# Expert weights of rank 1 loaded ahead, gathers four slots ahead, two row tiles turned behind products

## The chip, the cores and the metric

The kernel runs on one core of a Trainium2 chip. The metric is the device time of one execution in microseconds, from the host's view of the device; the profile's span, from the first to the last instruction, is a little shorter.

## The reference, cut to what matters

Two layers over 16 x 256 tokens of 512 channels. The first layer adds a condition and a feed-forward net with ternary weights. The second, which the change touches, is a depthwise causal convolution followed by a mixture of 8 experts, of which each token takes two:

```python
z = conv(x1, taps)                               # (4096, 512), x1 is the first layer's result
logits = z @ Wr
w, sel = top_k(logits, 2); w = softmax(w)
out = x1
for e in range(8):
    out += gate[:, e] * (z @ We[e] + be[e])      # gate is 0 but for the two experts chosen
```

`We[e]` is 512 x 512 in float32 (1 MB), `be[e]` has 512 values and is kept spread over the 128 partitions (256 KB).

## The kernel before, in words

**Stages.** The first layer and the router fill the span up to about 440 us. Then 32 groups of convolution matmuls run on TensorE (line 2059), 16 for each half of the tokens; ScalarE copies each group out of PSUM (`evict`, line 1257) and the rows z, with two gate values behind each, go to a scratch in DRAM (`store_z`, line 383): for each half three stores, of groups 0 to 7, 8 to 11 and 12 to 15. For the second half SP issues the first store and ScalarE's queue the other two. Meanwhile VectorE sorts the tokens by expert: experts are ranked by their number of tokens (`PERM`), and each rank gets whole slots of 128 rows. `MT` is 71 slots in all.

**A slot m**, on each engine in program order (loops `slot`, and `gather` and `scatter` on POOL):

- POOL gathers the slot's 128 rows of z from DRAM (`gather`, line 971, 128 x 514 words) into one of `UZ` = 7 buffers `ZR`. Gathers 0 to 2 wait for a flag on whether rows of the second half are needed; gather 3 waits for all stores.
- TensorE turns the rows (four transposes, `turn_r`, line 2168) into one of two PSUM banks. ScalarE copies them rounded (`z_high`, `ZH`, line 1311), VectorE subtracts that from the bank (`z_low`, `ZL`, line 1811) and works out the gate (line 1814).
- TensorE multiplies: 12 matmuls (line 2186), of ZH with both halves of the expert's weights and of ZL with the high half. In slot m the order is: turn m+1, then products m. There is one exception, `m + 1 == LATE` (= 3): tile 3 is turned behind products 2, and ScalarE and VectorE copy it behind slot 2's result.
- VectorE adds the bias (line 1829), ScalarE scales by the gate (line 1322): this is result m, in one of `UN` = 4 buffers `YS`.
- POOL adds the result into the output in DRAM (`scatter`, line 980) once result m is ready and SP has given leave (`rows_free`).

**POOL's order** is written out in lines 983 to 988: `UZ - 1` = 6 gathers, and then for each m gather m+6 and scatter m. POOL executes in order, so what waits there holds up everything behind it.

**SP** (`rows_of`, line 706) reads for each slot from m = 4 on how many scatters must have landed, as tokens meet in two slots, waits for them and raises `rows_free`. The count is at least that of the scatters up to m-4, and of scatters 0 to 3 for m = 4 to 7. Four calls in eight it also issues one quarter of a later rank's weights, with the rank's bias ahead of the first quarter (lines 723 to 731; rank 2 in slots 5 to 8, rank 3 in 13 to 16, and so on).

**Weights.** `WRAW[r]` takes the loaded weights of rank r, ScalarE rounds them (`high`, line 1270), VectorE subtracts (`low`, line 1645). For rank 0 `high` stands behind the eviction of group 28 and `low` ahead of the slots' first VectorE work. Both kinds of load of a rank count on one semaphore, which `high` waits for. Rank 0's weights are loaded when the ranks are known (lines 692 to 694), ahead of the second half's first store; rank 1's in slot 1 (lines 717 to 722), once the convolution and the table are done, because their place lay under the convolution's operands. `where` gives each rank its place among eleven, and the biases `BEB` took the last of them. `STEP` holds the differences of successive places, from which the table of weight places is added up.

**Buffers by address.** Everything is placed by hand in SBUF; the convolution's operands (`BD`) lie over places that the slots later use.

## Time and profile before

| | |
|---|---|
| median of 3 runs (lowest to highest) | 787.55 us (786.84 to 788.85) |
| the profiled execution's own time | 787.93 us |
| its span | 786.2 us |
| TensorE matmul, busy share | 93% |
| VectorE, ScalarE, POOL busy share | 67%, 58%, 63% |
| mean granted TensorE clock | 0.964 |
| chain that ended last: TensorE | 79% of the span |
| of it the slots' products (line 2186) | 21% |
| loads of weights | 256 KB each, 32 in all, 5.7 us to landing |

Times in the rows are in microseconds from the span's start, unless marked ns. PE is TensorE's matmul side, PEld its weight loads, DVE VectorE, ACT ScalarE, POOL GpSimd, SP SyncE; a q behind the name means the engine's sequencer, which issues DMAs and waits. `[1.05 <-DMA ...]` says that the engine idled 1.05 us before the instruction and what ended the idle time. A landing is counted from the start of the issuing instruction. The slots fill the span from about 530 us to its end.

### The profile page before, as it was taken

The page shows a single profiled execution, that of the slowest core. Times are in us where ns is not written, and L with a number is a line of the kernel's source. Part 1 is how long each engine was busy: PE and PEld are TensorE (multiplying, and loading weights), DVE is VectorE, ACT ScalarE, POOL GpSimd, SP SyncE. Part 2 cuts the span into 40 slices and gives each one's busy share as a digit, 9 for nine tenths or more (in the row PEclk, how much of TensorE's full clock was granted, in tenths as well). Part 3 has the DMA queues.
Part 4 walks back from the last instruction along what each step waited for, and adds up shares of the span by engine and source line. Part 5 has one row for each costly group of instructions (what it writes and reads, how often), then busy time and mean ns, then how long its engine had stood idle before and what let it go on. Part 6 is the DMA issues. An engine that isn't in the chain of part 4 may idle for free.

```text
span 786.2 us, 13697 instructions
## 1 busy us (share of the span) xinstructions
PE 732.0 (93%) x3888; PEld 482.0 (61%) x3888; DVE 524.7 (67%) x787; ACT 457.1 (58%) x743; POOL 495.7 (63%) x761
## 2 busy tenths in 40 slices
PE   7288999999999999999999779997899999999994
PEld 3032455555555555655555469996687788778883
DVE  1799788888888888668876433695555555555452
ACT  2877878778778777477876411572443444344331
POOL 1385888777877877657762420004678888787883
PEclk9679999999999999899999987999999999999998
DMA  9997356778776667457767457587899989999983
GB/s 346 402 331 234 87 106 148 152 141 160 146 141 142 145 147 168 91 111 148 148 111 124 94 107 163 108 215 160 202 213 223 193 183 226 212 193 187 164 157 44
DMA packets 233259, 133.09 MB, mean 169 GB/s; under 512 B 181122, under 2 KB 197506, under 8 KB 232162
## 3 DMA queue, kind: packets, MB, share of 16 engines
q1 hardware_dynamic: 212658, 93.98, 49.8%
q0 software_dynamic: 15904, 35.48, 23.6%
q10 hardware_dynamic: 4624, 2.77, 1.7%
q8 instruction: 33, 0.54, 0.3%
q14 instruction: 40, 0.33, 0.1%
HBM read 75.49 MB, written 37.82 MB: 144 GB/s over the span
## 4 chain that ended last, share of the span: by engine, by line
PE 79%; DMA 5%; DVE 5%; SPq 3%; ACT 3%; issue 2%; POOL 2%; POOLq 0%; DVEq 0%; ACTq 0%
PE PS L2186 21%; PE PS L1972 14%; PE PS L1989 14%; PE PS L2002 13%; PE PS L2059 6%; PE PS L2026 3%; PE PS L2168 3%; SPq L564 2%; DMA stage<-in_w1T 2%; PE PS L2035 2%; PE PS L2017 2%; DMA X<-in_x 1%; DMA ZR<-z_scratch,IDG 1%; DVE W L1648 1%; ACT JUNKW L1002 1%
## 5 line engine op out<-in xcount | busy, mean ns | idle before, releaser
L2186 PE MATMUL PS<-W,ZH 128*128 x568 | 183.3, 404 | 3.8 <-DVE ZL L1811 3.7
L971 POOL DMA_INDIRECT ZR<-z_scratch,IDG x71 | 76.3, 1074 | 91.1 <-DVE IDG L1780 61.7
L1322 ACT ACTIVATE YS<-YS,SG 128x512 f32<-128x512 f32 x71 | 51.4, 724 | 141.3 <-DVE YS L1829 141.3
L980 POOL DMA_INDIRECT out_x<-YS,IDS x71 | 112.6, 1586 | 32.3 <-ACT YS L1322 13.9
L1989 PE MATMUL PS<-W,QyT 128*128 128x512 bf16 x512 | 123.6, 386 | 2.0 <-DVE W L1360 2.0
L1972 PE MATMUL PS<-W,QyT 128*128 128x512 bf16 x512 | 124.4, 387 | 1.0 <-ACT QyT L1071 0.5
L2186 PEld LDWEIGHTS PS<-W,ZH 128*128 128x128 f32 x568 | 102.6, 190 | 25.5 <-issue 7.3
L2002 PE MATMUL PS<-W,QT 128*128 128x512 bf16 x512 | 116.1, 380 | 0.0
L2186 PE MATMUL PS<-W,ZL 128*128 x284 | 112.2, 395 | 0.0
L1811 DVE TENSOR_TENSOR ZL<-PS,ZH 128x512 fp32r<-128x512 f32 x71 | 49.1, 692 | 87.0 <-ACT ZH L1311 87.0
L1099 ACT ACTIVATE SG<-PS,sm 128x1024 f32<-128x1024 f32 x64 | 71.3, 1114 | 60.1 <-PE PS L1972 59.5
L1482 DVE TENSOR_TENSOR H<-SG,PS 128x1024 f32<-128x1024 f32 x64 | 77.9, 1217 | 20.7 <-PE PS L1989 16.2
L1989 PEld LDWEIGHTS PS<-W,QyT 128*128 128x128 bf16 x512 | 50.5, 99 | 64.8 <-issue 7.6
L1972 PEld LDWEIGHTS PS<-W,QyT 128*128 128x128 bf16 x512 | 50.6, 100 | 59.0 <-issue 8.1
L2002 PEld LDWEIGHTS PS<-W,QT 128*128 128x128 bf16 x512 | 50.2, 98 | 54.6 <-issue 1.3
L1105 ACT CAST Qh<-Ih 128x1024 bf16<-128x1024 int16 x64 | 66.7, 1043 | 25.0 <-DVE Ih L1496 24.6
L1488 DVE TENSOR_REDUCE sm<-H 128x1 f32<-128x1024 f32 x64 | 78.0, 1218 | 1.8
L2059 PE MATMUL PS<-BD,XW 128*128 128x128 f32 x512 | 64.2, 288 | 7.1 <-DMA BD<-taps_scratch 7.0
L1113 ACT ACTIVATE SG<-H 128x1024 f32<-128x1024 f32 x64 | 67.8, 1060 | 0.0
L2059 PEld LDWEIGHTS PS<-BD,XW 128*128 128x128 f32 x512 | 62.5, 204 | 8.1 <-DMA BD<-taps_scratch 6.8
L1829 DVE TENSOR_TENSOR YS<-PS,BEB 128x512 f32<-128x512 f32 x71 | 48.9, 689 | 27.5 <-PE PS L2186 27.5
L2186 PEld LDWEIGHTS PS<-W,ZL 128*128 128x128 f32 x284 | 53.7, 189 | 11.8
(285 smaller groups left out, 1135.0 us busy)
## 6 DMA issues: line engine op xcount, KB each, us to landing
X<-in_x SPq DMA_DIRECT2D x8, 1024.0 KB, 7.3
out_x<-X SPq DMA_DIRECT2D x32, 256.0 KB, 2.5
WRAW<-in_We SPq DMA_DIRECT2D x32, 256.0 KB, 5.7
ST<-out_x SPq DMA_DIRECT2D x28, 256.0 KB, 3.9
XR<-in_x SPq DMA_DIRECT2D x24, 256.0 KB, 4.4
stage<-in_w1T SPq DMA_DIRECT2D x4, 1024.0 KB, 14.9
stage<-in_w2T SPq DMA_DIRECT2D x4, 1024.0 KB, 11.9
stage<-in_w3T SPq DMA_DIRECT2D x4, 1024.0 KB, 18.2
```

Source lines behind the costliest of these rows:

```text
L971: pool.indirect_dma_start(ZR[m % UZ][:, 0:ZW].bitcast(I32), None, z_d, bass.IndirectOffsetOnAxis(IDG[:, m:m + 1].bitcast(U32), 0)) \
L980: pool.indirect_dma_start(x1_d, bass.IndirectOffsetOnAxis(IDS[:, m:m + 1].bitcast(U32), 0), YS[m % UN][:], None, bounds_check=TOK - 1, oob ...
L1099: nc.scalar.activation(SG[c][:], GP.rearrange("p a c -> p (a c)"), ACT.Silu, scale=OG[n % 2]).then_inc(silu_done, 1)
L1105: nc.scalar.copy(Qh[:, half], Ih[:, half]).then_inc(qh_done, 1)
L1113: nc.scalar.activation(SG[c][:], H[n % 2][:, half], ACT.Square, scale=FF ** -0.5, accum_out=(HSB if c else HSA)[n % 2]).then_inc(hsq_done, 1)
L1482: nc.vector.tensor_tensor(H[n % 2][:, half], SG[c][:], UP[c].rearrange("p a c -> p (a c)"), ALU.mult) \
L1488: nc.vector.tensor_reduce(HMC[n % 2][:, c:c + 1], H[n % 2][:, half], AX.X, ALU.max, apply_absolute_value=True).then_inc(hmc_done, 1)
L1972: i = nc.tensor.matmul(GP[:, a, :], QyT[t][:, k, :], W12[:, k, o:o + CH], start=(k == 0), stop=(k == KD - 1))
L1989: i = nc.tensor.matmul(UP[c][:, a, :], QyT[t][:, k, :], W12[:, k, o:o + CH], start=(k == 0), stop=(k == KD - 1))
L2002: i = nc.tensor.matmul(DN, QT[t][:, k, :], W3[:, k, :], start=(k == 0), stop=(k == KF - 1))
L2059: x = nc.tensor.matmul(bank[r % 4][:, P * i:P * i + P], rows, BD[:, GI * g + i, :, 1 - part, :], start=(part == 0), stop=(part == 1))
L2186: x = nc.tensor.matmul(bank[i], zz[i % 2][:, k, :], W2[:, bass.ds(q, 1), part, k, :].rearrange("p o d -> p (o d)"), start=(k == 0 and n == ...
```

## The change

Four edits in one diff. Rank 1's weights get the last place, where the biases lay, and the biases go to place 5 (words 10 to 12 x 2048), which convolution operands hold until group 6 of the second half; SP issues rank 1's four loads right behind rank 0's, then the first store of the second half, then the two biases of these ranks, once group 6 is done. The later ranks' loads stay where they were, and two waits move to rank 2's. POOL issues 4 gathers ahead of the loop instead of 6, and in the loop gather m+4 ahead of scatter m. TensorE turns tile 2 behind products 1 as it did tile 3 behind products 2. ScalarE and VectorE copy tile 3 ahead of slot 2's result, as every other tile.

```diff
--- before.py
+++ after.py
@@ -214,14 +214,14 @@
 
         NEXP = KD * D
         NR = NT * E
-        where = [9, 5, 6, 7, 4, 0, 2, 1]
+        where = [9, 10, 6, 7, 4, 0, 2, 1]
         W2 = place("W2", 0, [P, 11, 2, KD, D], F32R)
         WRAW = [place(f"WRAW{e}", (2 * where[e] + 1) * NEXP, [P, KD, D]) for e in range(E)]
         assert 2 * where[0] * NEXP == a_h
         YS = [place(f"YS{i}", 6 * NEXP + D * i, [P, D]) for i in range(UN)]
         ZH = [place(f"ZH{i}", 6 * NEXP + D * (UN + i), [P, KD, P], F32R) for i in range(2)]
         ZL = [place(f"ZL{i}", 6 * NEXP + D * (UN + 2 + i), [P, KD, P], F32R) for i in range(2)]
-        BEB = place("BEB", 2 * (where[0] + 1) * NEXP, [P, E, D])
+        BEB = place("BEB", 10 * NEXP, [P, E, D])
         a = a_T + RING * D
         assert a == 2 * (where[3] + 1) * NEXP
         ZR = [place(f"ZR{i}", a + ZP * ((i + 2) % UZ), [P, ZP]) for i in range(UZ)]
@@ -432,13 +432,14 @@
                 entries, engines=[engine], min_val=least, max_val=most,
                 skip_runtime_bounds_check_because="VectorE has kept the table's entries within these bounds")[1]
 
+        def load_bias(queue, r, expert):
+
+            queue.dma_start(BEB[:, r, :], be[bass.ds(expert, 1), :].broadcast_to([P, D])).then_inc(w_in[1][r % (E // 2)], 16)
+
         def load_expert(queue, r, expert, k):
 
-            signal = w_in[1][r % (E // 2)]
-            if k == 0:
-                queue.dma_start(BEB[:, r, :], be[bass.ds(expert, 1), :].broadcast_to([P, D])).then_inc(signal, 16)
             rows = We[bass.ds(expert, 1), :, :].rearrange("o (j k a) d -> k (o a) j d", j=NJ, k=KD)
-            queue.dma_start(WRAW[r][:, k, :], rows[k]).then_inc(signal, 16)
+            queue.dma_start(WRAW[r][:, k, :], rows[k]).then_inc(w_in[1][r % (E // 2)], 16)
 
         def over_slots(slot, load=None):
 
@@ -689,12 +690,17 @@
             def expert_of(r):
                 return sp.value_load(PERM[0:1, r:r + 1], min_val=0, max_val=E - 1)
 
-            first = expert_of(0)
-            for k in range(KD):
-                load_expert(sp, 0, first, k)
+            largest = []
+            for r in range(2):
+                largest.append(expert_of(r))
+                for k in range(KD):
+                    load_expert(sp, r, largest[r], k)
             sp.sem_inc(z_out[1], 1)
             sp.wait_ge(z_done, NG + SPLIT[1])
             store_z(sp, 1, 0)
+            sp.wait_ge(conv_done, NG + 7)
+            for r in range(2):
+                load_bias(sp, r, largest[r])
             sp.wait_ge(slots_done, 2)
             halves = [sp.value_load(FLAG[0:1, m:m + 1], min_val=1, max_val=49) for m in range(LATE)]
             for half in halves:
@@ -714,20 +720,17 @@
                     for j, count in enumerate(counts):
                         sp.wait_ge(y_out[j], count)
                 sp.sem_inc(rows_free, 1)
-                if m == 1:
-                    sp.wait_ge(conv_done, 2 * NG)
-                    sp.wait_ge(tab_done, NK // CC)
-                    second = expert_of(1)
-                    for k in range(KD):
-                        load_expert(sp, 1, second, k)
                 r, k = (m + 11) // E, (m + 11) % E
                 if 2 <= r < E and k < KD:
                     if k == 0:
                         expert[0] = expert_of(r)
                         if r == 2:
+                            sp.wait_ge(conv_done, 2 * NG)
+                            sp.wait_ge(tab_done, NK // CC)
                             sp.wait_ge(z_out[1], 49)
                         if r >= E // 2:
                             sp.wait_ge(wh_done, r - E // 2 + 1)
+                        load_bias(sp, r, expert[0])
                     load_expert(sp, r, expert[0], k)
 
             over_slots(rows_of)
@@ -950,7 +953,7 @@
 
             pool.memset(STEP[:], 1.0).then_inc(route_p, 1)
             pool.wait_ge(route_p, 7)
-            pool.memset(STEP[:, 0:1], -4.0)
+            pool.memset(STEP[:, 1:2], -4.0)
             pool.memset(STEP[:, 3:4], -3.0)
             pool.memset(STEP[:, 4:5], -4.0)
             pool.memset(STEP[:, 5:6], 2.0)
@@ -980,11 +983,11 @@
                 pool.indirect_dma_start(x1_d, bass.IndirectOffsetOnAxis(IDS[:, m:m + 1].bitcast(U32), 0), YS[m % UN][:], None,
                                         bounds_check=TOK - 1, oob_is_err=False, compute_op=ALU.add).then_inc(y_out[m % UN], 16)
 
-            for m in range(UZ - 1):
+            for m in range(UN):
                 gather(m)
             for m in range(MT):
-                if m + UZ - 1 < MT:
-                    gather(m + UZ - 1)
+                if m + UN < MT:
+                    gather(m + UN)
                 scatter(m)
 
 
@@ -1313,15 +1316,13 @@
             z_high(0, 0)
 
             def slot(m, i, _):
-                if m + 1 < MT and m + 1 != LATE:
+                if m + 1 < MT:
                     z_high(m + 1, (i + 1) % UN)
                 if (m + 4) % E == 0 and m + 4 < E * E:
                     high((m + 4) // E)
                 act.wait_ge(bank_read, m + 1)
                 act.wait_ge(gate_done, m + 1)
                 nc.scalar.activation(YS[i][:], YS[i][:], ACT.Copy, scale=SG2[i][:]).then_inc(ys_done, 1)
-                if m + 1 == LATE:
-                    z_high(m + 1, (i + 1) % UN)
 
             over_slots(slot)
 
@@ -1817,7 +1818,7 @@
             z_low(0, 0)
 
             def slot(m, i, e):
-                if m + 1 < MT and m + 1 != LATE:
+                if m + 1 < MT:
                     z_low(m + 1, (i + 1) % UN)
                 if (m + 3) % E < 2 and 0 < (m + 3) // E < E:
                     low((m + 3) // E, KD // 2 * ((m + 3) % E), KD // 2 * ((m + 3) % E + 1))
@@ -1833,8 +1834,6 @@
                     nc.vector.tensor_copy(BEF4[:], bank[6][0:1, UN * MT:UN * MT + UN])
                     nc.vector.tensor_copy(BEF[:].rearrange("o m j -> o j m"), bank[6][0:1, 0:UN * MT].rearrange("o (j m) -> o j m", j=UN)) \
                         .then_inc(first_done, 1)
-                if m + 1 == LATE:
-                    z_low(m + 1, (i + 1) % UN)
 
             over_slots(slot, lambda m, n: registers(TEXP[0:1, m:n], mybir.EngineType.DVE, 0, E - 1))
 
@@ -2174,7 +2173,7 @@
             def slot(m, i, q):
                 if m == 0:
                     pe.wait_ge(first_done, 1)
-                if m + 1 < MT and m + 1 != LATE:
+                if m + 1 < MT and m + 1 not in (2, LATE):
                     turn_r(m + 1, (i + 1) % UN)
                 pe.wait_ge(zl_done, m + 1)
                 if m % E == 0 and m < E * E:
@@ -2190,7 +2189,7 @@
                     for j in range(UN + 1):
                         x = nc.tensor.matmul(bank[6][0:1, MT * j:MT * j + MT], BEFF[:, j:j + 1], IDF[:, 0:MT], start=True, stop=True)
                     x.then_inc(turned, 1)
-                if m + 1 == LATE:
+                if m + 1 in (2, LATE):
                     turn_r(m + 1, (i + 1) % UN)
 
             over_slots(slot, lambda m, n: registers(TPLC[0:1, m:n], mybir.EngineType.PE, 0, 10))
```

## Rows read from the trace of the kernel before

**Rows 1.** Chain that ended last, its last products (start us, us, engine, line, count).

```profile
767.24 2.76 PE PS L2186 x12
```

**Rows 2.** Timeline of TensorE (start us, us, engine, line, operation, count, [idle before <-releaser]).

```profile
537.41 0.63 PE L2168 MATMUL PS<-IDF,ZR 128*128 128x128 f32 x4 [1.98 <-DMA ZR<-z_scratch,IDG]
...
542.31 0.78 PE L2191 MATMUL PS<-IDF,BEFF 128*1 128x71 f32 x10
543.93 0.66 PE L2168 MATMUL PS<-IDF,ZR 128*128 128x128 f32 x4 [0.85 <-DMA ZR<-z_scratch,IDG]
...
551.55 0.66 PE L2168 MATMUL PS<-IDF,ZR 128*128 128x128 f32 x4 [1.05 <-DMA ZR<-z_scratch,IDG]
553.00 0.72 PE L2186 MATMUL PS<-W,ZH 128*128 x2 [0.79 <-DVE ZL L1811]
...
569.00 0.60 PE L2168 MATMUL PS<-IDF,ZR 128*128 128x128 f32 x4
570.01 0.73 PE L2186 MATMUL PS<-W,ZH 128*128 x2 [0.41 <-DVE ZL L1811]
...
731.51 0.60 PE L2168 MATMUL PS<-IDF,ZR 128*128 128x128 f32 x4
...
744.29 0.60 PE L2168 MATMUL PS<-IDF,ZR 128*128 128x128 f32 x4
```

**Rows 3.** Timeline of POOL: scatters 0, 3, 4, gather 11, scatter 67.

```profile
548.97 1.63 POOL L980 DMA_INDIRECT out_x<-YS,IDS  x1 [0.30 <-ACT YS L1322]
...
558.56 1.59 POOL L980 DMA_INDIRECT out_x<-YS,IDS  x1 [0.30 <-issue]
...
564.73 1.59 POOL L980 DMA_INDIRECT out_x<-YS,IDS  x1 [3.29 <-SPq L716]
566.62 1.55 POOL L971 DMA_INDIRECT ZR<-z_scratch,IDG  x1 [0.30 <-issue]
...
769.17 1.55 POOL L980 DMA_INDIRECT out_x<-YS,IDS  x1 [1.66 <-ACT YS L1322]
```

**Rows 4.** Timeline of VectorE: rank 0's low half, low half of row tile 1.

```profile
531.23 2.28 DVE L1648 TENSOR_TENSOR W<-WRAW,W 128x2048 fp32r<-128x2048 f32 x1
...
538.69 0.69 DVE L1811 TENSOR_TENSOR ZL<-PS,ZH 128x512 fp32r<-128x512 f32 x1 [1.04 <-ACT ZH L1311]
```

**Rows 5.** Timeline of SP's queue: rank 0's loads, the store, rank 3's first bias.

```profile
510.59 2.87 SPq L441 DMA_DIRECT2D WRAW<-in_We  x4
516.55 0.57 SPq L383 DMA_DIRECT2D z_scratch<-ZS  x1
...
592.57 0.34 SPq L439 DMA_DIRECT2D BEB<-in_be  x1
```

**Rows 6.** Tile z_scratch, 516 to 518: landing of the store at 516.55.

```profile
DMA to landing us min/median/max: 9.1/9.1/9.1
```

**Rows 7.** Busy time by stretch: PE, PEld, DVE, ACT, POOL, then PEclk, DMA share, GB/s.

```profile
512.00:514.00 2.00, 2.00 (x26) 2.00 (x26) 1.90 (x5) 1.92 (x10) 0.00 (x0) 1.00 0.97 255
538.00:540.00 2.00, 2.00 (x7) 1.57 (x6) 0.87 (x2) 0.58 (x1) 0.00 (x0) 0.53 1.25 173
```

**Rows 8.** Timeline of ScalarE: rank 0's weights rounded, results 57 and 67.

```profile
527.49 1.90 ACT L1273 CAST W<-WRAW 128x2048 fp32r<-128x2048 f32 x1
...
735.73 0.72 ACT L1322 ACTIVATE YS<-YS,SG 128x512 f32<-128x512 f32 x1 [1.99 <-DVE YS L1829]
...
767.67 0.72 ACT L1322 ACTIVATE YS<-YS,SG 128x512 f32<-128x512 f32 x1 [2.02 <-DVE YS L1829]
```

**Rows 9.** Tile ZR, landing of gathers: 566 to 568, 592:607, 618:634, 715:762.

```profile
DMA to landing us min/median/max: 6.5/6.5/6.5
DMA to landing us min/median/max: 4.4/5.8/6.2
DMA to landing us min/median/max: 4.6/5.7/7.1
DMA to landing us min/median/max: 4.2/4.6/5.8
```

## The prediction

> **What bounds the kernel now.** I read the chain that ended last first, then the engines in the stage that the diff touches. The chain's last link before the tail is a slot's twelve products, 2.76 us [rows 1]. In the slot loop TensorE repeats one pattern: the four transposes that turn the rows of slot m+1, then the products of slot m. Four such rounds, from the turn of slot 58 at 731.51 to that of slot 62 at 744.29, last 12.78 us, so 3.19 us a slot with no idle time shown [rows 2]. What can be gained lies in the first slots. Turn 2 waits 0.85 us and turn 4 waits 1.05 us for gathered rows, and the products of slot 3 wait 0.79 us for the low half (ZL) of their rows: 2.69 us together [rows 2]. What can be lost lies with POOL. It issues gathers and scatters in one order, and each waits behind the one before it. Scatter 4 sits idle for 3.29 us because SP must first see scatter 3 land: 558.56 to 564.73 is 6.17 us from start to start, and the gather behind it follows 1.89 us later, at 566.62 [rows 3]. Today that is gather 11, not due until slot 10. So TensorE bounds the stage, and POOL's order is what can come to bound it.
>
> **The start of the slots.** Rank 1's four loads and its bias leave slot 1, and the wait of turn 4 lies after them. But the new order also moves turn 2 behind products 1. BEFF's matmuls end at 542.31 + 0.78 = 543.09 [rows 2], so products 1 run from 543.1 to 545.9 [rows 1], and turn 2 stands there. From a turn's start to the end of its copies: turn 1 at 537.41 [rows 2], ZL finished at 538.69 + 0.69 = 539.38 [rows 4], so 1.97 us. Products 2 therefore start at 547.8 and end at 550.6. Turn 3 follows, its copies are ready at 552.6 (they now stand ahead of slot 2's bias add and scaling, so they wait for nothing else), and products 3 start at 552.6 instead of 553.00. Gain 0.4 us. Ends: 0, and 2.69 if all three idle pieces vanish. I take 0.4, since the order itself puts 1.97 us of copies between products 1 and products 2. The result of slot 2 comes about 2.7 us later on VectorE and ScalarE for the same reason; scatter 2 waits for it, and gather 7 stands behind scatter 2. Scatter 3 hangs on result 3, which moves with products 3, so it starts near 558.2.
>
> **Weights and biases on SP's queue.** Four loads take 2.87 us to issue from 510.59; four more end by 516.4, and the store behind them was issued at 516.55 when its results were ready [rows 5]: no delay at the issue. The biases (two DMAs of 256 KB) now stand behind that store, which landed 9.1 us after its issue [rows 6], at 525.7. One megabyte ahead of them that was not there costs up to 4.1 us at the 255 GB/s of the loads' own stretch [rows 7]. So bias 0 lands between 525.7 and about 530.7. Who waits: ScalarE's first rounding of the weights, at 527.49 for 1.90 us [rows 8], behind it three evictions and the last store, and then VectorE's subtraction at 531.23 [rows 4]. VectorE leaves 531.23 - 529.39 = 1.84 us of cover, so the delay on the path is between 0 and 530.7 + 1.9 - 531.2 = 1.4 us. I take 0, because the weights may use DMA time that was idle before the store; 1.4 stays in the range. SP's moved waits (all convolutions, the table) are long met in slot 5, and its bias issue per rank keeps its place ahead of that rank's weights. The exchanged places of rank 1 and the biases, and the changed entry of STEP, alter addresses and no instruction: 0, nothing to hide.
>
> **Gathers four ahead.** No gather or scatter is added, but gather m+5 now follows scatter m, where it was gather m+7. The place behind scatter 4, so far gather 11's, becomes gather 9's. Scatter 4 still waits for scatter 3: 558.2 + 6.17 = 564.4; gather 9 starts at 566.3. The gather of that place landed 6.5 us after its start [rows 9], while rank 2's weights were loading: 572.8. Turn 9 began at 569.00 so far, and products 8, which stand behind it on TensorE, at 570.01 [rows 2]. Now turn 9 can start at 572.8 and products 8 at 573.2: 3.2 us lost, the 0.4 us of the start already in it. Ends: with the shortest landing of the quiet slots, 4.2 [rows 9], 0.9; with the longest, 7.1 [rows 9], 3.8. TensorE then stands idle for some 4 us. Its nearest like stall, 1.98 us ahead of turn 1 [rows 2], was followed by a stretch at a granted clock of 0.53 [rows 7], nearly all of it at 1.2 GHz: slot 0 took 4.9 us from turn 1 at 537.41 to 542.31 against 3.19 [rows 2], 1.7 us more. I take 1.7 from that row; the other end is 0.
>
> **The later loads.** Once POOL has no lead, each gather hangs on a result four slots back. Result 57 is ready at 735.73 + 0.72 = 736.45 [rows 8], and turn 62 starts 7.84 us later [rows 2]. An idle POOL starts a scatter 769.17 - (767.67 + 0.72) = 0.78 us after the result [rows 3, 8], and the gather 1.89 us behind that. Left for the landing: 7.84 - 2.67 = 5.17 us. In the quiet slots the median landing is 4.6 [rows 9], which fits. During weight loads the median is 5.7 or 5.8 and the longest 6.2 to 7.1 [rows 9], which does not: 0.6 over by the median, 1.0 to 1.9 by the longest. A stall sets back the later results too, so it is paid once a load, not once a gather. Five loads remain after rank 2's (ranks 3 to 7; the first at 592.57 [rows 5]). I take 0.8 us each, between the median's excess and the smaller peak's: 4.0 us. Ends: 0, if a slower TensorE leaves DMA time so that landings shrink, and 5 x 1.9 = 9.5.
>
> The page "DMA: Bandwidth & Descriptors" of the Trainium skill (section "Anatomy of one DMA — SWDGE (gpsimd) path") fits such a DMA as 2.0 us plus its bytes at 436 GB/s, which gives an estimate of 2.6 us for these 263 KB. By that rule no gather would be late and the sum would be the start's gain alone, 787.1; the trace differs, as its shortest landing in the quiet slots is 4.2.
>
> **Sum.** 3.2 + 1.7 + 4.0 = 8.9 us later. The profiled execution took 787.93 us (span 786.2 and 1.73 around it), 0.38 above the median of the runs, 787.55; on the median the changed kernel comes to 796.5. This case's own ends: 787.55 + 0.9 = 788.4, and + 3.8 + 1.7 + 9.5 = 802.5. Its chance is 0.58.
>
> **Rivals.**
> - *Only slot 8 stalls.* Landings shrink once TensorE has been set back, and the later loads cost nothing. For it: the quiet slots fit with 0.5 us to spare. Against: a load brings its 1.25 MB whatever the pace. 3.2, with or without 1.7: 790.8 to 792.5. Chance 0.17.
> - *All gathers land in time.* With rank 1's loads gone and two gathers fewer in flight, DMA queues are short and landings stay near the 4.2 of [rows 9]; gather 9 then costs 0.9 at most, and the start gives 0.4 back. Time 787.1 to 788.4. Against it speaks 6.5 in gather 11's place, where rank 2's loads still come. The fit of the Trainium skill's page named above would have it so. Chance 0.14.
> - *Faster: the start's idle pieces close.* If rows 2 and 3 are copied faster than 1.97 us, or products 2 find them ready, the 2.69 us of idle time go, and if gather 9 lands within its cover nothing is paid back: 784.9. It decides at one point: scatter 3 must land early enough that gather 9 is in place by 570. For it: gathers 2 to 4 no longer share the DMA engines with rank 1. Chance 0.11.
>
> **How the numbers follow.** About 0.3% (2.4 us) is what a measurement of this kernel can tell from no change. Slower by more: the forecast but for a little of its low end, and the first rival: 0.72. Within: the second rival and those low ends, 0.17. Faster by more: 0.11. The range leaves out the third rival below and the last of the worst sum above: 786.5 to 802.0.
>
> **What would show it.** In the changed profile turn 9 waits 3 to 4 us for the gathered rows and products 8 start near 573; after it the granted clock dips once; scatters start 0.8 us behind their results; TensorE waits for gathered rows again about once per load. If turn 9 starts without a wait the main step is wrong; if it waits and nothing later does, the step on the later loads. If TensorE is idle before slot 0 longer than before, the bias was late.

## The result and the profile after

The changed kernel takes **806.19 us** (median of 4 runs, 804.25 to 807.71) beside 787.84 for the kernel before in the same comparison: a ratio of **1.0232, interval 1.0206 to 1.0258**. It is slower, as forecast, but by 18.35 us where 8.9 were forecast, and it lies above the range's upper end of 802.0. The profiled execution took 807.71 us, with a span of 805.9 against 786.2, so it shows 19.7 us to account for.

The page of the changed kernel: the chain that ended last (shares of the span), then the costliest groups, whose last column is the idle time just before them and what ended most of it. Lines have moved: turns are L2167, products L2185, gathers L974, scatters L983.

```profile
PE 66%; DMA 14%; issue 6%; DVE 4%; SPq 4%; POOL 3%; ACT 2%; POOLq 0%; DVEq 0%; ACTq 0%
...
L983 POOL DMA_INDIRECT out_x<-YS,IDS x71 | 113.5, 1598 | 54.7 <-ACT YS L1325 26.0
...
L2167 PE MATMUL PS<-IDF,ZR 128*128 128x128 f32 x284 | 44.8, 282 | 20.5 <-DMA ZR<-z_scratch,IDG 20.5
```

The last chain was 79% TensorE before; now DMA holds 14% of it. TensorE idles 20.5 us ahead of its turns, all of it for gathered rows. POOL, which issues those gathers, idles 26.0 us for results: it no longer runs ahead.

The timeline of TensorE (start us, us, engine, line, operation, count, [idle before <-releaser]): slot 0's turns and products, BEFF's matmuls, products 2 and 3, turn 9 and products 8, turn 10, then every wait for rows of half a microsecond or more up to slot 47 but that of turn 42.

```profile
537.99 2.09 PE L2167 MATMUL PS<-IDF,ZR 128*128 128x128 f32 x8 [4.74 <-DMA ZR<-z_scratch,IDG]
540.56 1.22 PE L2185 MATMUL PS<-W,ZH 128*128 x2 [0.49 <-DVE ZL L1812]
...
545.41 0.78 PE L2190 MATMUL PS<-IDF,BEFF 128*1 128x71 f32 x10
...
551.08 0.72 PE L2185 MATMUL PS<-W,ZH 128*128 x2 [1.49 <-DVE ZL L1812]
...
556.02 0.72 PE L2185 MATMUL PS<-W,ZH 128*128 x2 [1.05 <-DVE ZL L1812]
...
576.77 1.11 PE L2167 MATMUL PS<-IDF,ZR 128*128 128x128 f32 x4 [4.59 <-DMA ZR<-z_scratch,IDG]
577.54 1.20 PE L2185 MATMUL PS<-W,ZH 128*128 x2
...
582.55 0.60 PE L2167 MATMUL PS<-IDF,ZR 128*128 128x128 f32 x4
...
600.39 0.66 PE L2167 MATMUL PS<-IDF,ZR 128*128 128x128 f32 x4 [1.67 <-DMA ZR<-z_scratch,IDG]
...
627.23 0.66 PE L2167 MATMUL PS<-IDF,ZR 128*128 128x128 f32 x4 [0.98 <-DMA ZR<-z_scratch,IDG]
...
655.54 0.66 PE L2167 MATMUL PS<-IDF,ZR 128*128 128x128 f32 x4 [2.06 <-DMA ZR<-z_scratch,IDG]
...
682.86 0.66 PE L2167 MATMUL PS<-IDF,ZR 128*128 128x128 f32 x4 [1.54 <-DMA ZR<-z_scratch,IDG]
...
711.93 0.66 PE L2167 MATMUL PS<-IDF,ZR 128*128 128x128 f32 x4 [1.57 <-DMA ZR<-z_scratch,IDG]
```

Turns 9, 15, 23, 31, 39 and 47 are eight slots apart but for the first step: one wait for each rank whose weights load meanwhile, ranks 2 to 7. The rounds of [rows 2] had no such waits.

POOL's timeline: scatters 3 and 4, gather 9 and scatter 8.

```profile
561.47 1.59 POOL L983 DMA_INDIRECT out_x<-YS,IDS  x1 [0.36 <-issue]
...
567.69 1.59 POOL L983 DMA_INDIRECT out_x<-YS,IDS  x1 [3.35 <-SPq L722]
569.58 1.62 POOL L974 DMA_INDIRECT ZR<-z_scratch,IDG  x1 [0.30 <-DVE SG L1815]
...
585.13 1.59 POOL L983 DMA_INDIRECT out_x<-YS,IDS  x1 [4.33 <-ACT YS L1325]
```

The block answers [rows 3] number for number: 6.22 us from scatter 3 to scatter 4 (6.17 before), 1.89 more to the gather behind it. That gather is now 9, due at once, where it was 11. The first three start 3.3 us later than forecast, because slot 0 began later. Result 8 is ready at 584.30, and scatter 8 starts 0.83 us behind it: an idle POOL, as forecast.

To see where everything went, I take each kernel's starts of products from its TensorE timeline and measure stage by stage from the convolution's last matmul. In us:

| | to products 0 | 0 to 3 | 3 to 8 | 8 to 16 | 16 to 56 | 56 to 70 |
|---|---|---|---|---|---|---|
| before | 4.39 | 15.20 | 17.01 | 26.46 | 132.21 | 44.34 |
| after | 7.31 | 15.46 | 21.52 | 29.65 | 138.03 | 47.54 |
| difference | 2.92 | 0.26 | 4.51 | 3.19 | 5.82 | 3.20 |

The differences add to 19.9, the span's 19.7 to 0.2. None is in the start's favour.

**Why slot 0 is late.** SP's queue after:

```profile
509.91 6.36 SPq L442 DMA_DIRECT2D WRAW<-in_We  x8
516.39 0.57 SPq L383 DMA_DIRECT2D z_scratch<-ZS  x1
517.15 5.07 SPq L437 DMA_DIRECT2D BEB<-in_be  x2
```

The store is issued on time, as in [rows 5]. The DMA engines are what changed. Busy time by stretch of the kernel before (PE, PEld, DVE, ACT, POOL, then PEclk, DMA share, GB/s; the share adds up the time of all packets over the 16 engines, and a share over 1 means that packets overlap):

```profile
516.00:520.00 4.00, 4.00 (x44) 4.00 (x44) 3.89 (x6) 2.83 (x15) 0.00 (x0) 1.00 0.68 229
...
524.00:528.00 4.00, 4.00 (x45) 4.00 (x44) 3.10 (x6) 2.83 (x13) 0.00 (x0) 1.00 0.28 81
...
532.00:536.00 4.00, 2.04 (x17) 1.63 (x15) 3.72 (x10) 1.36 (x3) 3.28 (x2) 1.00 0.60 101
```

The same stretches after, and three behind turn 9's wait:

```profile
516.00:520.00 4.00, 4.00 (x45) 4.00 (x44) 3.86 (x7) 2.83 (x15) 0.00 (x0) 1.00 1.06 253
...
524.00:528.00 4.00, 4.00 (x45) 4.00 (x44) 3.06 (x7) 2.27 (x11) 0.00 (x0) 1.00 1.13 207
...
532.00:536.00 4.00, 1.25 (x12) 1.06 (x10) 3.76 (x9) 1.18 (x3) 2.48 (x2) 1.00 1.23 169
...
578.00:580.00 2.00, 2.00 (x6) 1.52 (x6) 0.87 (x2) 0.51 (x1) 1.70 (x2) 0.50 1.08 272
580.00:582.00 2.00, 2.00 (x7) 1.52 (x6) 0.00 (x0) 0.00 (x0) 0.80 (x1) 0.50 1.06 266
582.00:584.00 2.00, 2.00 (x12) 1.69 (x11) 0.69 (x1) 0.42 (x1) 0.00 (x0) 0.95 1.09 293
```

Before, the engines had room in two stretches (shares of 0.68 and 0.28) and were quieter again while gathers 0 and 1 were under way (0.60). What the change puts there fills the room, and the backlog reaches the gathers (1.23). Landing of the store issued at 516.39, after ([rows 6] had 9.1):

```profile
DMA to landing us min/median/max: 13.0/13.0/13.0
```

Landing of the gathers, after: 529 to 532, 567 to 570, 592 to 607, 618 to 634, 715 to 762 (the last four answer to [rows 9]).

```profile
DMA to landing us min/median/max: 6.9/7.3/7.8
...
DMA to landing us min/median/max: 7.1/7.1/7.1
...
DMA to landing us min/median/max: 5.1/6.1/6.9
...
DMA to landing us min/median/max: 4.6/6.1/6.5
...
DMA to landing us min/median/max: 4.2/4.5/5.6
```

In the first of these windows the kernel before has 4.4 to 5.5. So gather 0, issued at the same time (530.09 against 530.23), lands 3.2 us later, and turn 0 waits 4.74 us for it. The change puts two things there, rank 1's megabyte ahead of the store and both biases (256 KB each) behind it. Every run below that starts slot 0 late has the megabyte ahead of slot 0 and the biases in this place, so how the delay divides between them is not shown.

### The profile page after: what moved, and what is told of

Read it like the earlier page. It is cut to its first block, busy times and chain, and to the rows that moved or that the text cites. A ratio compares the mean times of both kernels' runs of the same rounds, so it can differ in the third digit from the quotient of the medians.

```text
span 805.9 us, 13656 instructions
## 1 busy us (share of the span) xinstructions
PE 735.0 (91%) x3847; PEld 483.2 (60%) x3888; DVE 525.5 (65%) x787; ACT 457.8 (57%) x743; POOL 493.3 (61%) x761
## 4 chain that ended last, share of the span: by engine, by line
PE 66%; DMA 14%; issue 6%; DVE 4%; SPq 4%; POOL 3%; ACT 2%; POOLq 0%; DVEq 0%; ACTq 0%
PE PS L2001 14%; PE PS L1988 13%; PE PS L1971 13%; PE PS L2185 9%; DMA ZR<-z_scratch,IDG 6%; PE PS L2058 6%; PE PS L2025 3%; DMA out_x<-YS,IDS 3%; DMA stage<-in_w1T 2%; PE PS L2034 2%; PE PS L2016 2%; PE PS L2167 2%; DMA X<-in_x 1%; POOL out_x L983 1%; SPq L565 1%
## 5 line engine op out<-in xcount | busy, mean ns | idle before, releaser
L2185 PE MATMUL PS<-W,ZH 128*128 x568 | 185.3, 408 | 3.5 <-DVE ZL L1812 3.4
L983 POOL DMA_INDIRECT out_x<-YS,IDS x71 | 113.5, 1598 | 54.7 <-ACT YS L1325 26.0
L974 POOL DMA_INDIRECT ZR<-z_scratch,IDG x71 | 72.2, 1017 | 91.7 <-DVE IDG L1781 61.7
L1988 PE MATMUL PS<-W,QyT 128*128 128x512 bf16 x499 | 122.5, 385 | 2.7 <-DVE W L1361 2.0
L1971 PE MATMUL PS<-W,QyT 128*128 128x512 bf16 x498 | 122.6, 386 | 2.3 <-ACT QyT L1074 0.9
L2185 PEld LDWEIGHTS PS<-W,ZH 128*128 128x128 f32 x568 | 103.6, 192 | 23.8 <-issue 5.1
L2001 PE MATMUL PS<-W,QT 128*128 128x512 bf16 x498 | 113.9, 379 | 0.9 <-issue 0.2
L2185 PE MATMUL PS<-W,ZL 128*128 x284 | 112.9, 398 | 0.0
L2167 PE MATMUL PS<-IDF,ZR 128*128 128x128 f32 x284 | 44.8, 282 | 20.5 <-DMA ZR<-z_scratch,IDG 20.5
```

What stands on the lines that cost most here:

```text
L974: pool.indirect_dma_start(ZR[m % UZ][:, 0:ZW].bitcast(I32), None, z_d, bass.IndirectOffsetOnAxis(IDG[:, m:m + 1].bitcast(U32), 0)) \
L983: pool.indirect_dma_start(x1_d, bass.IndirectOffsetOnAxis(IDS[:, m:m + 1].bitcast(U32), 0), YS[m % UN][:], None, bounds_check=TOK - 1, oob ...
L1971: i = nc.tensor.matmul(GP[:, a, :], QyT[t][:, k, :], W12[:, k, o:o + CH], start=(k == 0), stop=(k == KD - 1))
L1988: i = nc.tensor.matmul(UP[c][:, a, :], QyT[t][:, k, :], W12[:, k, o:o + CH], start=(k == 0), stop=(k == KD - 1))
L2001: i = nc.tensor.matmul(DN, QT[t][:, k, :], W3[:, k, :], start=(k == 0), stop=(k == KF - 1))
L2185: x = nc.tensor.matmul(bank[i], zz[i % 2][:, k, :], W2[:, bass.ds(q, 1), part, k, :].rearrange("p o d -> p (o d)"), start=(k == 0 and n == ...
```

## The experiments

They stand in three groups of four, `e1` to `e4`, `e5` to `e8` and `e9` to `e12`. Those of a group shared a chip and its runs of the kernel before, whose medians were 789.38, 788.14 and 788.85; across groups, ratios are what compares. "Slot times" are measured as in the table above.

### Four gathers ahead, alone

```diff
-            for m in range(UZ - 1):
+            for m in range(UN):
...
-                if m + UZ - 1 < MT:
-                    gather(m + UZ - 1)
+                if m + UN < MT:
+                    gather(m + UN)
```

> The kernel before with one edit: POOL gathers four slots ahead. Theory A (each part adds its own price, and POOL's lead is the main one): slot 8 waits about 5 us for gather 9 and slot 8 then runs 2 us slower at the lower clock, and later loads stall TensorE again for about 10 us in all; the 3.0 us by which slot 0 was late in the changed kernel are absent: 787.8 + 15 to 17 = 803 to 805. Rival B (the weights ahead of the stores fill the DMA queues, and gathers are late for that): four ahead alone costs at most the stall of slot 8, 790 to 794.

Measured 805.12 us, 1.0200 (1.0178 to 1.0221). POOL's order alone is nearly the whole loss. Its start is that of before (4.64 us to products 0, then 15.11 to products 3); the rest is 22.88, 28.19, 140.57 and 47.38. TensorE's timeline has the same wait at turn 9, and its waits from 605 us on (us in total, times, longest) show the later ones:

```profile
575.44 1.12 PE L2168 MATMUL PS<-IDF,ZR 128*128 128x128 f32 x4 [4.39 <-DMA ZR<-z_scratch,IDG]
```

```profile
PE PS L2168 <- DMA ZR<-z_scratch,IDG: 9.6, 8, 2.8
```

### The rest of the change, six gathers ahead

```diff
-            for m in range(UN):
+            for m in range(UZ - 1):
...
-                if m + UN < MT:
-                    gather(m + UN)
+                if m + UZ - 1 < MT:
+                    gather(m + UZ - 1)
```

(against the changed kernel)

> The changed kernel with POOL's six gathers ahead again. Theory A: slot 0 is still 3.0 us late, nothing waits for gathers after slot 2: 787.8 + 3 = 789.8 to 791.8. Rival B: the late landings stay, since the weights stay where the change puts them: 797 to 803.

Measured 791.81, 1.0034 (1.0017 to 1.0051). The two halves add up: 1.0200 x 1.0034 = 1.0234, the change's 1.0232. From products 8 on every slot is as in before; the loss is at slot 0 (8.40 us to products 0). In the table of waits TensorE has one for rows, turn 0's:

```profile
PE PS L2167 <- DMA ZR<-z_scratch,IDG: 5.1, 1, 5.1
```

### The turns' and copies' order alone

```diff
-                if m + 1 < MT and m + 1 != LATE:
+                if m + 1 < MT and m + 1 not in (2, LATE):
                     turn_r(m + 1, (i + 1) % UN)
...
-                if m + 1 == LATE:
+                if m + 1 in (2, LATE):
                     turn_r(m + 1, (i + 1) % UN)
```

(with the copies `z_high` and `z_low` of slot 3 in the ordinary place, as in the change)

> The kernel before with rows of slots 2 and 3 turned behind products and tile 3 copied ahead of slot 2's result. Theory A: from the end of slot 0's products to the start of slot 3's it was 10.6 us before and 10.5 after the change, so the orders are worth nothing: 787.0 to 788.6. Rival C (two copies of 1.95 us now stand open, where one stood): 789 to 790.

Measured 788.83, 0.9984 (0.9969 to 0.9999): within the 0.3% that a measurement tells. Products 3 start 15.10 us after products 0, 0.1 earlier than in before. The gain of this order that was forecast at 0.4 us is not there to speak of.

### The weights and biases alone

```diff
-            for m in range(UN):
+            for m in range(UZ - 1):
...
-                if m + 1 < MT and m + 1 not in (2, LATE):
+                if m + 1 < MT and m + 1 != LATE:
                     turn_r(m + 1, (i + 1) % UN)
...
-                if m + 1 in (2, LATE):
+                if m + 1 == LATE:
```

(the changed kernel with POOL's order and all turns and copies as in before)

> The kernel before with rank 1's weights issued with rank 0's and the biases in their new place. Theory A: the extra 1.25 MB stand ahead of the second half's stores, gather 0 lands 3 us later, slot 0 starts 3 us later; slots 1 to 4, now without rank 1's loads beside them, give back up to 1.0: 789.8 to 791.0. Rival D (what slot 1 no longer carries repays it all): 787 to 788.

Measured 790.27, 1.0014 (1.0000 to 1.0027). Products 0 start 8.28 us after the convolution, 3.9 later than in before, and products 3 follow 1.06 us sooner (14.14): turns 2 and 4 wait for no rows (0.85 and 1.05 us before), though products 3 wait 2.06 us for their low half instead of 0.79. The profile thus has 2.8 us of loss; the profiled execution (792.03) lies 1.8 above its own median, so the runs show less of it, by themselves too little to tell from none.

### Five gathers ahead

```diff
-            for m in range(UN):
+            for m in range(UN + 1):
...
-                if m + UN < MT:
-                    gather(m + UN)
+                if m + UN + 1 < MT:
+                    gather(m + UN + 1)
```

(against the changed kernel)

> The changed kernel with five gathers ahead. Theory A (a gather must land within the lead that POOL's order leaves it: 5.2 us with four ahead, one slot or 3.2 us more with five): 8.4 us cover every landing seen (at most 7.8), so the later stalls vanish and slot 9 may wait 1 us for gather 10: 790.5 to 793. Theory F (scatters issued earlier among the gathers slow the DMA queues, by as much for each gather less): half of the loss of four ahead stays, 797 to 800.

Measured 794.41, 1.0075 (1.0048 to 1.0102). Turn 9's long wait is gone, but 2.2 us of TensorE's waits remain (at turns 10, 13, 18 and 19, the longest 0.7): 28.26 us from products 8 to 16, 133.79 from 16 to 56. That is 1.4 us over the expected range, and it lies 0.4% above six ahead. A lead of one slot more takes away most of the loss; the waits say that it does not take all. Of the 133.79 not all is the lead's, as the third experiment, with six ahead, took 133.63 there.

Theory A's 8.4 us hold only for a POOL that is idle when a result is ready. With more than four ahead it is not. Its timeline in the kernel before, scatter 56, gather 63 and scatter 57:

```profile
736.70 1.59 POOL L980 DMA_INDIRECT out_x<-YS,IDS  x1 [0.30 <-ACT YS L1322]
738.59 0.98 POOL L971 DMA_INDIRECT ZR<-z_scratch,IDG  x1 [0.30 <-issue]
739.88 1.59 POOL L980 DMA_INDIRECT out_x<-YS,IDS  x1 [0.30 <-ACT YS L1322]
```

A scatter and a gather take POOL 3.18 us, and TensorE's slot takes 3.19. So a delay once taken, as at scatter 4 [rows 3], is hardly worked off: scatter 57 starts 3.43 us behind result 57 (736.45, by [rows 8]), not 0.78. The prediction read the 3.19 as TensorE's bound and did not see that POOL's round is as long. With five ahead, scatter 13 and gather 19:

```profile
600.42 1.59 POOL L983 DMA_INDIRECT out_x<-YS,IDS  x1 [0.30 <-issue]
602.32 0.99 POOL L974 DMA_INDIRECT ZR<-z_scratch,IDG  x1 [0.31 <-DVE SG L1815]
```

Scatter 13 starts 3.7 us behind its result (ready at 596.74). Gather 19 then has 6.3 us until TensorE is free for turn 19, at 608.62; it lands after 6.9, and turn 19 waits 0.66.

### No loads of ranks 3 to 7: four ahead, and the kernel before

```diff
-                if 2 <= r < E and k < KD:
+                if 2 <= r < 3 and k < KD:
                     if k == 0:
```

(in both kernels, with what waits for those ranks; the first also has the edit of the first experiment)

> The kernel before with four gathers ahead, and without the weights of ranks 3 to 7: their loads, their rounding and their subtraction are left out, and the slots of these ranks use rank 2's weights and bias. Theory A (the later stalls come with the loads): against the same kernel with six ahead only slot 8's stall and the clock after it are left, 6 to 8 us, and at most 2 more in quiet slots: 788 to 793. Theory H (with four ahead POOL's round of result, scatter, gather and landing is slower than TensorE's whatever is loaded): 15 us slower than that control, 797 to 801.

> The control: the kernel before (six ahead) without the loads, rounding and subtraction of ranks 3 to 7, whose slots use rank 2's weights and bias. Theory A: the loads themselves cost TensorE nothing before; only the 0.9 us by which VectorE's subtractions lengthen each round of eight slots go, five times: 782 to 784.5. Rival (DMA load shortens something else on the path): under 781.

Measured 795.58, 1.0099 (1.0065 to 1.0133) for four ahead, and 784.23, 0.9944 (0.9929 to 0.9960) for the control, as its theory A had it. Without the loads four ahead still costs 11.35 us (9.7 in the profiles), between the two expectations (4 to 9 over the control by A, 13 and more by H). In slot times: 2.88 more than the control from products 3 to 8 and 2.61 from 8 to 16, both around turn 9, where rank 2's weights still load (the 2.88 understates it, as the control itself takes 18.63 there against before's 17.01, at a granted clock of 0.91); then only 2.2 over the forty slots from 16 to 56, where four ahead with loads lost 8.4 (140.57 - 132.21); and 1.8 at the end. TensorE's waits for rows from 605 us on, without loads:

```profile
PE PS L2164 <- DMA ZR<-z_scratch,IDG: 2.1, 5, 0.8
```

They were 9.6 us with them. The landings of that stretch (605 to 790) reach 5.6 us; with loads, in the first experiment, 8.0:

```profile
DMA to landing us min/median/max: 3.4/4.5/5.6
```

So most of the later losses come with the loads, but not all: without them are left a quarter of the waits (2.1 of 9.6) and a third of the slot times (2.2 + 1.8 of 8.4 + 3.0). Of the five waits left, those at turns 44 and 69 (0.18 and 0.59) follow landings of 5.6, longer than the 5.17 us that the prediction worked out as the time left. Those at turns 42, 59 and 60 (0.79, 0.34 and 0.16) follow scatters 37 and 54, which start 1.66 and 2.06 us behind their results.

### Turn 3 ahead of products 2, rank 1's loads in slot 3

```diff
-                if m == 1:
+                if m == 3:
                     sp.wait_ge(conv_done, 2 * NG)
```

(in the kernel before, with all exceptions for `LATE` taken out)

> The kernel before with rank 1's loads issued in slot 3 instead of slot 1 and every tile turned and copied in the normal order (no exception for tile 3). Theory A (what the first slots lose is the wait of gather 4 beside rank 1's loads and copies that stand open): products 3 start 1 to 2 us sooner: 785.8 to 787.3. Rival G (the loads only move to where ScalarE waits for them, or turn 3 ahead of products 2 waits for gather 3): 787.8 to 789.5.

Measured 789.11, 1.0013 (0.9999 to 1.0027). Products 3 come 2.25 us earlier (12.95), and by products 8 it is given back (19.19): ScalarE's rounding of rank 1's weights waits for the loads, and products 6 wait behind it for their low half. ScalarE's timeline, then TensorE's:

```profile
558.36 1.91 ACT L1273 CAST W<-WRAW 128x2048 fp32r<-128x2048 f32 x1 [2.51 <-DMA WRAW<-in_We]
```

```profile
562.22 0.72 PE L2182 MATMUL PS<-W,ZH 128*128 x2 [1.60 <-DVE ZL L1809]
```

Theory A fell here and G held: the idle time of the first slots that the prediction's fastest rival wanted to close is not free where the loads move with it. It covers rank 1's loads.

### Where rank 1's loads may stand

The last four ask whether the megabyte is cheap anywhere. The first has the weights of `e4_weights_alone` and six ahead, with the four loads moved:

```diff
             for k in range(KD):
                 load_expert(sp, 0, largest[0], k)
...
             store_z(sp, 1, 0)
...
                 load_bias(sp, r, largest[r])
+            for k in range(KD):
+                load_expert(sp, 1, largest[1], k)
```

> e4_weights_alone with one thing moved: rank 1's four loads stand on SP's queue behind the second half's store and the two biases, instead of ahead of them. Nothing is left out. In e4 products 0 began 8.28 us after the conversion's last matmul (4.39 in before) and the kernel came out at 790.27. Theory A (what the start pays for is the megabyte itself, because it shares the DMA engines with the second half's stores and with gather 0, wherever in that stretch it stands): the store from SP lands earlier, but the loads now share the engines with ScalarE's store and gather 0; products 0 begin 6.4 to 8.5 us after the conversion; 789 to 791 us. Rival Q (the price is the place in the queue: the store waits behind the loads that were issued before it on the same queue): products 0 begin 4.4 to 5.4 us after; 786 to 788 us, since slots 1 to 4 then run as in e4, without rank 1's loads beside their gathers.

Measured 792.83, 1.0042 (1.0029 to 1.0054), against 1.0014 with the loads ahead of the store. Rival Q falls and theory A's direction holds: products 0 start 8.84 us after the convolution, where Q had at most 5.4. But that lies over A's 8.5, and the time over its 791. The store from SP now lands after 12.1 us (13.2 with the loads ahead of it), but ScalarE's first one takes 16.4 (its landing, in the first fence) and turn 0 waits longer than ever (TensorE's timeline, in the second).

```profile
DMA to landing us min/median/max: 16.4/16.4/16.4
```

```profile
540.54 2.12 PE L2171 MATMUL PS<-IDF,ZR 128*128 128x128 f32 x8 [6.27 <-DMA ZR<-z_scratch,IDG]
```

The granted clock is lower behind the longer wait: from products 0 to 8 this kernel takes 33.68 us at 0.87, and the one with the loads ahead of the store 31.16 at 0.95.

The second leaves the loads in slot 1, as in before, and only takes out the exceptions for `LATE`; the third also moves the loads up to gather 0's landing, out of their place in slot 1:

```diff
                 if m == 1:
+                    sp.wait_ge(conv_done, 2 * NG)
+                    sp.wait_ge(tab_done, NK // CC)
+                    sp.wait_ge(zr_in[0], 16)
+                    second = expert_of(1)
+                    for k in range(KD):
+                        load_expert(sp, 1, second, k)
                     sp.wait_ge(first_done, 2)
```

> The kernel before with turn 3 and the two copies of slot 3 in the ordinary place (ahead of products 2), as in e6, but rank 1's loads left where before has them, in slot 1. Nothing is left out. In e6 products 3 began 2.25 us earlier than in before, and this was given back by products 8, because ScalarE's copy of rank 1's weights waited 2.51 us for the loads, which began 0.95 us later than in before. Theory A: products 3 begin 12.9 to 13.3 us after products 0; the copy of the weights waits about 1.5 us instead of 2.5, and about 0.5 to 1.2 us of the gain is kept at products 8 (17.01 in before, 19.19 less p3's 12.95 is not to be compared alone: the sum of the two was 32.21 in before, here 31.0 to 31.7); 786.3 to 787.5 us, 0.2% or less under before. Rival R (the loads land when the gathers beside them let them, not when they are issued): the sum of the two is as before, 32.0 to 32.4, and the time is before's within 0.1%.

> e10_no_late with rank 1's loads issued on SP as soon as gather 0 has landed (about 534.7 us) instead of in slot 1 (545.9 us). Nothing is left out. Theory A (the loads are cheap where nothing on the way to products 0 uses the DMA engines, and dear ahead of gather 0): products 0 begin 4.2 to 5.2 us after the conversion, as in before; gathers 1 and 2 land later by some 2 us each, which slot 0's wait for the counts covers; products 3 begin 12.9 to 13.5 after products 0 and the copy of rank 1's weights waits for nothing, products 8 17.0 after products 3; 785 to 786.5 us, 0.2 to 0.4% under before. Rival S (a megabyte beside gathers 1 and 2 is as dear as one beside gather 0): products 2 wait for the rows of slot 2, products 3 begin 15 us or more after products 0, and the time is 787.5 us or more.

Loads in slot 1: 788.26, 0.9991 (0.9982 to 1.0000). From products 0 to 8 it takes 14.22 + 17.31 = 31.53 us, 0.68 less than before's 32.21, and the rounding waits 0.63 us: the sum is A's, but products 3 come later than its 12.9 to 13.3, and the time is within 0.1% of before's, as R had it: a gain too small to tell from none. Loads behind gather 0: 790.54, 1.0026 (1.0013 to 1.0039). Rival S holds: products 0 are on time (4.27), but turn 2 waits 3.73 us instead of the 0.85 of [rows 2], and products 3 come 17.57 us after products 0. TensorE's timeline:

```profile
546.62 0.66 PE L2164 MATMUL PS<-IDF,ZR 128*128 128x128 f32 x4 [3.73 <-DMA ZR<-z_scratch,IDG]
```

The fourth joins the loads behind the store with the order without `LATE`:

> e9_loads_behind_store with turn 3 and the two copies of slot 3 in the ordinary place (ahead of products 2). Nothing is left out. Theory A: the start as in e9 (products 0 6.4 to 8.5 us after the conversion), products 3 12.9 to 13.6 us after products 0 (14.14 in e4), products 8 17.0 after products 3: 0.6 to 1.3 us under e9, 788 to 790. Rival: turn 3 stands behind its rows there, and the time is e9's within 0.1%.

Measured 790.59, 1.0021 (1.0011 to 1.0032), 0.2% or 2.2 us under the same loads with `LATE`: more than the 0.6 to 1.3 that theory A gave, though less than the 0.3% that a measurement tells. Products 3 come 12.74 us after products 0, with nothing to wait for, but products 0 are 8.86 us behind the convolution. No kernel that does the whole computation beats the one before by what a measurement can tell.

## Why the prediction missed

**POOL bounds once its lead is gone: shown.** The change is slower by the mechanism that carried the forecast, and the first experiment has it alone. The other three cases fell with it: all gathers in time, only slot 8 stalls, the start's idle pieces close.

**Slot 8's stall, forecast 3.2 us with the start's 0.4 in it: 4.5.** Each link is in [rows 3] and in the fence on POOL above: scatter 4 behind scatter 3's landing (6.17 forecast, 6.22 measured), the gather 1.89 us later (1.89). The gather's landing was taken at 6.5 and took 7.1, and the start's 0.4 did not come.

**The lower clock, forecast 1.7: 2.2.** After turn 9's wait of 4.59 us the granted clock stood at 0.50, the level of 1.2 GHz, until 582 (the stretches above). Products 8 took 5.17 us (577.54 to 582.71), and 3.00 in the kernel before (570.01 to 573.01).

**The first step that failed: weights and biases at 0.** The prediction asked who waits for bias 0, bounded its landing between 525.7 and 530.7, and took 0 for the path. The bias did land at 529.70 (issued at 517.15), and the chain it followed did absorb that: ScalarE's rounding waited 2.28 us, and VectorE's subtraction began at 531.65 instead of the 531.23 of [rows 4]. ScalarE's timeline, then VectorE's:

```profile
529.72 1.90 ACT L1276 CAST W<-WRAW 128x2048 fp32r<-128x2048 f32 x1 [2.28 <-DMA BEB<-in_be]
```

```profile
531.65 2.31 DVE L1649 TENSOR_TENSOR W<-WRAW,W 128x2048 fp32r<-128x2048 f32 x1 [0.50 <-ACT W L1276]
```

What it didn't follow is the other users of the same DMA engines: the store (13.0 us to landing instead of 9.1: 3.9 more, near the 4.1 that the prediction allowed the bias), ScalarE's first store behind it (11.8 instead of 8.5), and gather 0, for which TensorE waits with no cover at all. In place of 0, slot 0 begins 2.9 us late. It named this as the thing that would prove it wrong (TensorE idle longer before slot 0), but blamed the bias; the bias was late and covered, the gather was late and had no cover. The loads behind the store show that their place in SP's queue is not the cause: there the store lands sooner than with the loads ahead of it and slot 0 is later.

**The second: the start's gain of 0.4.** The prediction had products 3 start 14.8 us after products 0 (552.6 after 537.80); it took 15.46 (556.02 after 540.56). Of the 0.66 missing, 0.26 goes before products 1, since products 0 ran at the lower clock to the end, and 0.4 after: products 1 and 2 took 2.9 us each where 2.8 were counted, and from turn 2 and turn 3 to the products behind them it is 2.1 us each, where [rows 2, 4] gave 1.97. With the wait of 1.49 us that the new order puts ahead of products 2, and 1.05 ahead of products 3, no idle time is won. The order alone, in the third experiment, brings 0.1.

**The third, and the largest: the later loads at 4.0.** The test was right (5.17 us left for a landing, longer ones stall TensorE) and so was "once a load": turns 15, 23, 31, 39 and 47. The price was not. Measured on those turns: 1.67, 0.98, 2.06, 1.54 and 1.57, together 7.8 against 5 x 0.8. The 0.8 stood between the median's excess and the smaller peak's. What decides is the landing of that turn's own gather: 6.9, 6.3, 7.3, 6.7 and 6.8 us, and each less the 5.17 is the wait, to 0.15 us. Gathers 23 and 31, the shortest and the longest:

```profile
DMA to landing us min/median/max: 6.3/6.3/6.3
...
DMA to landing us min/median/max: 7.3/7.3/7.3
```

The scatters ahead of these gathers start 0.8 us behind their results, so it is the landing, and not POOL, that is late beside the loads. The path loses less than the 7.8, since the 0.4 us that a rank's first products waited for their low half (0.41 at products 8 [rows 2]) are gone for ranks 1 to 6.

And 0 was taken for the slots without loads, as their median of 4.6 fits. From products 56 to 70, where no weights load, the changed kernel loses 3.2 us, of which 2.0 are TensorE's waits for rows. About half of these, at turns 63 and 69 (0.36 and 0.59), follow landings of 5.6 and 5.9. The others, at turns 59, 60 and 62 (0.67, 0.09 and 0.30), follow a step that no term has: scatter 54 starts late, and so does scatter 37 ahead of turn 42's wait of 1.39. POOL's timeline:

```profile
685.27 2.37 POOL L983 DMA_INDIRECT out_x<-YS,IDS  x1 [1.82 <-issue]
...
745.94 1.59 POOL L983 DMA_INDIRECT out_x<-YS,IDS  x1 [2.22 <-issue]
```

Their results were ready at 683.60 and 743.88, 1.67 and 2.06 us before; gather 59, behind scatter 54, lands in a mere 4.2 us.

**The sum.** Forecast: 3.2 + 1.7 + 4.0 = 8.9. Measured by stage: 3.2 at the start (2.92 + 0.26), 4.5 for turn 9's wait, 3.2 in slots 8 to 16 (2.2 by the clock, the rest for turn 15), 5.8 from 16 to 56, 3.2 to the end; 19.9 in the profiled execution, 18.35 by the medians. The range's end was drawn from 3.8 + 1.7 + 9.5; it had room for the later loads, but none for a late start, whose upper bound of 1.4 belonged to another wait.

What stays open: why scatters 37 and 54 start late. All three kernels with four ahead have it, with loads or without, by the same 1.66 to 1.67 and 2.06 us, and the profile names nothing that they wait for. Open too are 1.2 us of the 3.2 at the end, which stand in no wait, and how the late start divides between weights and biases.

## What to carry to other kernels

A load moved ahead was paid here by whoever next needed the DMA engines, not only by what stands behind it in its queue: read the DMA share stretch by stretch from the new place to the first transfer that an engine waits for, and count the free share (here 0.68 and 0.28) as cover that is used up. When a queue loses its lead, hold the time that is left against the landings beside a load (6.3 to 7.3 us here), not against the median of a group, and hold the queue's own round against that of the engine it feeds: at 3.18 us beside 3.19 it cannot catch up. Idle time of TensorE at the start of a stage may be what covers a load: close it, and the next wait is that load's.

## What the runs showed of the hardware

Rank 1's megabyte made a gather late in each of the places tried beside the second half's stores or the first gathers: turn 0 waits 4.74 us in the changed kernel and 6.27 with the loads behind the store (1.40 in before), and turn 2 waits 3.73 with them behind gather 0 (0.85 in before). In the last case SP's loads, from 537.2 on, delayed the store that ScalarE had issued at 534.0: it landed after 12.3 us, against 9.6 in before. The page "DMA: Bandwidth & Descriptors" of the Trainium skill (section "Queues, rings and completion order") has each DMA engine take the queues with work in turn, a packet at a time. By that a queue's order protects nothing on another queue, and the trace agrees: ScalarE's store at 526 took 8.5 us in before, 11.8 in the changed kernel and 16.4 with the loads behind SP's store.

Gathers of 263 KB stayed above that page's fit, which the prediction cited (an estimate of 2.6 us): in the stretch with no weights loading the shortest landing was 3.4 us and the median 4.5.
